# Handing one stage over to the next: waits for placed rows, a last store and constants moved past the barrier

### Which function is being tuned?

```python
x = x + gelu(layernorm(x) @ w1 + b1) @ w2 + b2          # end of the first layer
...
q = einsum('oc,bct->bot', Wq, x) + bq                   # x: (8, 256, 512)
k = einsum('oc,bct->bot', Wk, kv) + bk
v = einsum('oc,bct->bot', Wv, kv) + bv
attn = softmax(where(kv_mask, einsum('bhqd,bhdk->bhqk', q * scale, k), -inf))   # 16 heads, d = 16
mean = einsum('bhqk,bhkd->bhqd', attn, v)
std = sqrt(relu(einsum('bhqk,bhkd->bhqd', attn, v * v) - mean * mean))
out = (masked_instance_norm(x) * std + mean) * mask
```

### What was edited?

SyncE no longer waits, at the end of the first block, for the placed rows and the last store, but only for the values (`vv_made`). The placed rows count on two semaphores, one for each half, which live on into the style stage: PE waits there for half 0 and the constant rows ahead of its first pair, and for half 1 ahead of its ninth step of pairs. The six constant rows are now issued between the two halves. The last store counts on a semaphore of its own, which SyncE waits for in the style stage behind the loads of batch 1. PE waits for the identity only ahead of its first transposition, and for `place` ahead of batch 0; DVE makes the signs `minus_odd` ahead of their first use.

```diff
--- before.py
+++ after.py
@@ -985,6 +985,7 @@
         g_hi_made, g_lo_made = sem("g_hi_made"), sem("g_lo_made")
         o_added, res_biased, x_made = sem("o_added"), sem("res_biased"), sem("x_made")
         ident_made = attn.ident_made
+        self.last_stored = last_stored = nc.alloc_semaphore(f"{name}_last_stored")
 
 
     def load_constants(sp):
@@ -1031,9 +1032,10 @@
         style.load(sp)
         step(B - 1, last=True)
         style.rows(sp)
-        store(sp, B - 1)
-        sp.wait_ge(stored, DMA * B)
-        style.all_placed(sp)
+
+        sp.wait_ge(x_made, NT * B)
+        sp.dma_start(x_out[B - 1].rearrange("(j p) d -> p j d", p=P), x_res[:, :, :]).then_inc(last_stored, DMA)
+        style.values_made(sp)
 
 
     def make_rstd(pool, b):
@@ -1371,7 +1373,11 @@
     c_lo_made, x_lo_made = sem("c_lo_made"), sem("x_lo_made")
     key_made, ones_made = sem("key_made"), sem("ones_made")
     projected, qk_hi_made, qk_lo_made = sem("projected"), sem("qk_hi_made"), sem("qk_lo_made")
-    rows_written, placed = [sem(f"rows_written{n}") for n in range(4)], sem("placed")
+    rows_written = [sem(f"rows_written{n}") for n in range(4)]
+
+    self.placed = placed = [nc.alloc_semaphore(f"{name}_in_placed{t}") for t in range(2)]
+    self.placed_by = (10 * DMA, 4 * DMA)
+    self.last_stored = mlp.last_stored
     v_made, vv_made = sem("v_made"), sem("vv_made")
 
     ORDER = ("k0", "k1", "q0", "q1", "v0", "v1")
@@ -1411,26 +1417,28 @@
         sp.wait_ge(mlp.h_summed, mlp.m_all * (B - 1) + 6)
         for written in rows_written:
             sp.wait_ge(written, 2 * DMA)
-        for t in range(2):
+        def place(t):
             for kind in range(2):
                 src = self.qk_rows[kind, t].rearrange("p r t -> (p r) t").rearrange(
                     "(j e x) t -> e x j t", e=2, x=3 * D)
                 for e in range(2):
                     sp.dma_start((q_stack, k_stack)[kind][64 * e:64 * e + 3 * D, 0, 4 * t:4 * t + 4, :]
-                                 .bitcast(F32), src[e]).then_inc(placed, DMA)
+                                 .bitcast(F32), src[e]).then_inc(placed[t], DMA)
+
+        place(0)
         sp.wait_ge(key_made, 1)
         sp.wait_ge(ones_made, 1)
         for e in range(2):
             row = 64 * e + 3 * D
             sp.dma_start(k_stack[row:row + 1, 0, :, :].bitcast(F32),
-                         key_row[:, :].bitcast(F32).unsqueeze(1).to_broadcast([1, NB, T])).then_inc(placed, DMA)
+                         key_row[:, :].bitcast(F32).unsqueeze(1).to_broadcast([1, NB, T])).then_inc(placed[0], DMA)
             sp.dma_start(q_stack[row:row + 1, 0, :, :].bitcast(F32),
-                         ones_row[0:1, :].unsqueeze(1).to_broadcast([1, NB, T])).then_inc(placed, DMA)
+                         ones_row[0:1, :].unsqueeze(1).to_broadcast([1, NB, T])).then_inc(placed[0], DMA)
             sp.dma_start(k_stack[row + 1:row + 3, 0, :, :].bitcast(F32),
-                         ones_row[:, :].unsqueeze(1).to_broadcast([2, NB, T])).then_inc(placed, DMA)
-
-    def all_placed(sp):
-        sp.wait_ge(placed, 14 * DMA)
+                         ones_row[:, :].unsqueeze(1).to_broadcast([2, NB, T])).then_inc(placed[0], DMA)
+        place(1)
+
+    def values_made(sp):
         sp.wait_ge(vv_made, 1)
 
 
@@ -1535,7 +1543,7 @@
                     m += 1
         ins.then_inc(projected, 1)
 
-    self.load, self.rows, self.all_placed = load, rows, all_placed
+    self.load, self.rows, self.values_made = load, rows, values_made
     self.round_c, self.round_x, self.square_v = round_c, round_x, square_v
     self.round_w, self.round_qk = round_w, round_qk
     self.split_w, self.split_c, self.split_x = split_w, split_c, split_x
@@ -1622,7 +1630,7 @@
         return (len(PRE) + MID[key]) % 2
 
     with ExitStack() as ctx:
-        sems = []
+        sems = [*made.placed, made.last_stored]
 
         sb = Gaps(nc, name, made.taken, SB_END)
 
@@ -1813,6 +1821,7 @@
                 load_xc(1, 0)
                 load_xc(1, 1)
                 load_keep(1)
+                sp.wait_ge(made.last_stored, DMA)
                 sp.wait_ge(ones_made, 1)
                 for e in range(2):
                     row = 64 * e + 3 * D
@@ -2187,6 +2196,11 @@
                 def split_max(b, s):
                     half = MAXES[s]
                     n = 2 * (b + 1 - half) + half
+                    if isinstance(n, int) and n < 1:
+                        dve.wait_ge(ident_made, 3)
+                        nc.vector.tensor_reduce(minus_odd[:, :], ident[0:2 * HT, 1:2 * HT:2], axis=AX.X,
+                                                op=ALU.add, negate=True).then_inc(odd_made, 1)
+                        dve.wait_ge(odd_made, 1)
                     dve.wait_ge(max_hi_made, n + 1)
                     if not (isinstance(n, int) and n < 1):
                         dve.wait_ge(max_written, DMA * n)
@@ -2282,11 +2296,6 @@
                     dve.wait_ge(styled, B + t)
                     nc.vector.tensor_tensor(xf[:, t, :], xf[:, t, :], mean[:, t, :], ALU.add
                                             ).then_inc(finished, 1)
-
-                dve.wait_ge(ident_made, 3)
-                nc.vector.tensor_reduce(minus_odd[:, :], ident[0:2 * HT, 1:2 * HT:2], axis=AX.X,
-                                        op=ALU.add, negate=True).then_inc(odd_made, 1)
-                dve.wait_ge(odd_made, 1)
 
                 def step(b, par, kind="mid", first=False, second=False, tail=0):
                     late = kind != "pre" and not first
@@ -2391,7 +2400,9 @@
                     n, p = (b + 1, 1 - par) if s >= LAG else (b, par)
                     j, t = m // 2, 2 * (m % 2) + i
                     if m % 8 == 0 and i == 0:
-                        if not (isinstance(n, int) and n < 1):
+                        if isinstance(n, int) and n < 1:
+                            pe.wait_ge(made.placed[m // 8], made.placed_by[m // 8])
+                        else:
                             pe.wait_ge(stacked[m // 8], 4 * DMA * n)
                             if m == 0:
                                 pe.wait_ge(mask_placed, 2 * DMA * n)
@@ -2405,6 +2416,8 @@
 
                 def turn_max(b, s):
                     half = MAXES[s]
+                    if isinstance(b, int) and b < 0:
+                        pe.wait_ge(ident_made, 3)
                     pe.wait_ge(mx2_made, 2 * (b + 1 - half) + half + 1)
                     wait_half(b, (s, "max"))
                     for i in range(TB):
@@ -2450,9 +2463,6 @@
                     if i == 1 and is_sum:
                         ins.then_inc(weighed, 1)
 
-                pe.wait_ge(ident_made, 3)
-                pe.wait_ge(ones_made, 2 + GROUPS)
-
                 def step(b, par, kind="mid", first=False):
                     for s in range(STEPS):
                         def weigh_part(is_sum):
@@ -2480,6 +2490,7 @@
                                 project(b, key)
 
                 step(-1, 1, "pre")
+                pe.wait_ge(ones_made, 2 + GROUPS)
                 pe.wait_ge(ones_placed, 4 * DMA)
                 step(0, 0, first=True)
                 with pe.Fori(0, (B - 2) // 2) as i:
```

### What does the profiler show before the change?

One profiled execution on the slowest core, in us unless ns is written; L12 is line 12 of the kernel. 1 busy time (PEld: TensorE's weight loads), 2 busy tenths in 40 slices (PEclk: granted clock), 3 DMA queues, 4 the chain that ended last, 5 costly groups with the idle time before them and its releaser, 6 DMA issues. The chain is left out here.

```text
span 1817.6 us, 32721 instructions
## 1 busy us (share of the span) xinstructions
PE 1610.0 (89%) x11072; PEld 1111.4 (61%) x11072; DVE 1169.2 (64%) x2301; ACT 965.8 (53%) x2062; POOL 322.3 (18%) x336
## 2 busy tenths in 40 slices
PE   5889999989899999779999999948999899899993
PEld 5777777777777777668888888823333333323320
DVE  5777777798888888764222222347787777768762
ACT  3666666676666666552111111204576566666674
POOL 3011111121111111112222222210121302212112
PEclk9899999999999999979999999967999999999997
DMA  6344444465444444522111012263465466546511
GB/s 214 72 101 102 105 104 103 114 165 141 113 120 117 117 119 107 158 106 87 36 36 35 35 35 67 93 122 100 126 155 145 116 167 137 139 125 168 120 58 60
DMA packets 139761, 197.30 MB, mean 109 GB/s; under 512 B 20432, under 2 KB 72280, under 8 KB 139640
## 3 DMA queue, kind: packets, MB, share of 16 engines
q1 hardware_dynamic: 134280, 181.05, 38.4%
q0 software_dynamic: 3024, 10.23, 1.8%
q10 hardware_dynamic: 2336, 4.46, 0.7%
HBM read 93.75 MB, written 42.73 MB: 75 GB/s over the span
## 5 line engine op out<-in xcount | busy, mean ns | idle before, releaser
L2171 DVE TENSOR_REDUCE style_mx<-style_ps_a 128x2 f32<-128x1024 f32 x256 | 308.7, 1221 | 54.3 <-PE style_ps_a L2400 52.3
L2013 ACT ACTIVATE style_probs<-style_ps_s 128x1024 f32<-128x1024 f32 x256 | 261.4, 1021 | 137.8 <-PE style_ps_s L2424 120.8
L453 ACT ACTIVATE attn_sc<-attn_sc,attn_neg_max 128x256 f32<-128x256 f32 x512 | 254.3, 503 | 79.5 <-DVE attn_neg_max L614 78.3
L614 DVE CUSTOM_DVE_ANT_0 attn_sc<-attn_sc,attn_mask_add 128x256 f32<-128x256 f32 x512 | 210.8, 467 | 18.4 <-DVE attn_sc L603 0.2
L1183 DVE TENSOR_TENSOR mlp_g_lo<-mlp_g,mlp_g_hi 128x512 fp32r<-128x512 f32 x64 | 53.9, 842 | 261.3 <-POOL mlp_g_hi L1071 261.3
L1132 ACT ACTIVATE mlp_g<-mlp_ps_h,mlp_b_col 128x256 f32<-128x256 f32 x128 | 53.7, 471 | 289.0 <-PE mlp_ps_h L1249 289.0
L463 ACT ACTIVATE attn_probs_t<-attn_ps_t 128x1024 f32<-128x1024 f32 x128 | 130.8, 1022 | 138.8 <-PE attn_ps_t L829 138.6
L2424 PEld LDWEIGHTS style_ps_s<-style_q_stack,style_k_stack 51*128 51x128 f32 x512 | 48.7, 186 | 237.2 <-ACT style_probs L2013 204.6
L2424 PE MATMUL style_ps_s<-style_q_stack,style_k_stack 51*128 51x512 f32 x512 | 130.4, 506 | 37.2 <-ACT style_probs L2013 24.9
L829 PE MATMUL attn_ps_t<-attn_ident,attn_sc 128*128 128x128 f32 x1024 | 140.3, 282 | 23.8 <-ACT attn_probs_t L463 23.8
L603 DVE TENSOR_TENSOR attn_sc<-attn_ps_s,attn_mask_mul 128x1024 f32<-128x1024 f32 x128 | 155.6, 1216 | 0.1
(11 more groups left out here) (211 smaller groups left out, 3462.6 us busy)
## 6 DMA issues: line engine op xcount, KB each, us to landing
attn_q_stack<-attn_qk_hi SPq DMA_DIRECT2D x256, 64.0 KB, 2.0
attn_k_stack<-attn_qk_hi SPq DMA_DIRECT2D x240, 64.0 KB, 2.0
style_qk_rows<-style_qk_hi SPq DMA_DIRECT2D x28, 512.0 KB, 3.0
style_q_stack<-style_qk_rows SPq DMA_DIRECT2D x32, 384.0 KB, 6.7
style_k_stack<-style_qk_rows SPq DMA_DIRECT2D x32, 384.0 KB, 9.4
attn_q_stack<-attn_qk_lo SPq DMA_DIRECT2D x128, 64.0 KB, 2.0
x<-attn_x_res SPq DMA_DIRECT2D x16, 512.0 KB, 3.0
attn_k_stack<-attn_qk_lo SPq DMA_DIRECT2D x120, 64.0 KB, 2.0
```

What stands on the lines that cost most here:

```text
L453: nc.scalar.activation(sc[:, u % NS, h, t, :], sc[:, u % NS, h, t, :], ACT.Exp, bias=neg_max[:, u % NS, h, t:t + 1], scale=-1.0, accum_out ...
L614: nc.vector.tensor_tensor_reduce(out=sc[:, s, h, t, :], in0=sc[:, s, h, t, :], in1=mask_add[:, t, :], scale=-1.0, scalar=3e38, op0=ALU.add ...
L2013: nc.scalar.activation(probs[:, hg % 2, 2 * m:2 * m + 2, i, :], ps_s[:, :, :], ACT.Exp, scale=SCALE).then_inc(exped, 1)
L2171: nc.vector.tensor_reduce(mx[:, 2 * (m % 2) + i, m // 2 % 4::4], ps_a[:, half_of(b, key), :, :], axis=AX.X, op=ALU.max).then_inc(turn_read, 1)
```

### How long did it take before?

| | |
|---|---|
| time, median of 3 | 1819.24 us (1817.93 to 1825.03) |
| profiled execution, its own time | 1819.37 us |
| its span in the trace | 1817.6 us |
| PE busy | 1610.0 us (89%) |
| DVE busy | 1169.2 us (64%) |
| ACT busy | 965.8 us (53%) |
| POOL busy | 322.3 us (18%) |
| mean granted clock of PE | 0.957 of full speed |

### What did the forecast say?

The store's landing was taken to bound the hand-over, then batch 1's mask: 13 us if all counted (1806 us), about 6 us kept, so 1813 us, between 1806 and 1818.5; chances 0.30 faster by over 0.5%, 0.64 within, 0.06 slower.

### Did it help?

Change in run time: -0.40%.

| | before | after |
|---|---|---|
| time, median of 20 runs each | 1819.26 us (1813.58 to 1826.06) | 1813.19 us (1807.18 to 1819.51) |
| ratio to before | | 0.9960, 95% interval 0.9950 to 0.9971 |
| profiled execution, span | 1817.6 us | 1810.5 us |
| mean granted clock of PE | 0.957 | 0.961 |

The changed kernel is faster by 0.4%: 6.1 us by the medians, 7.3 us by the ratio, 5.3 to 9.1 us by its interval. A ratio is taken over all runs and is not the quotient of the two medians.

The account below looks back on a forecast made before the run.

Parts of the forecast that it names:

- What held the start: Hand-over to the style stage: the MLP's last store, queued behind the placed rows, lands at about 1206.1 us and ends the wait.
- Where the start would go: Style stage begins about 1.6 us after POOL's squares, at 1196.1 us instead of 1207.73 us, 11.6 us earlier.
- What has landed by then: At the new stage start, about 1196.1 us, half the placed rows and the constants should have landed.
- What takes the start's gain back: After four maxima DVE, there at about 1201.7 us, needs batch 1's mask, queued behind the store and both 512 KB loads.
- When the mask lands: Store lands near 1206 us, 1 MB more takes at least 2.5 us; mask at about 1208.7 us, its row before at 1214.77.
- How much is lost at the mask: DVE's wait for batch 1's mask leaves a gain of about 6 us of the 13 us at the start.
- The sum: Whole kernel: about 6 us gained at the mask row, everything later shifting with it, giving 1813 us.
- The identity's 1.6 us: PE's start no longer waits for the identity (1207.73 to 1209.33 us), taking another 1.6 us off it.
- The other side: PE's early start and stop for the mask keep its clock low well into batch 0, costing 12 us: about 1825 us; slower 0.06.

### Why the prediction came out

The kernel took 1813.19 us where 1813 us was forecast, 6.1 us less than before. The main cause is as forecast: SyncE no longer holds the barrier between the two stages until the placed rows and the last store of the MLP have landed. With only these waits put back, the style stage started 14.5 us after the store's issue instead of 7.2 us, and the time was 1816.67 us, 0.9986 of before (interval 0.9970 to 1.0002), against 0.9960 (0.9950 to 0.9971) for the whole change. The steps, one by one:

- **What held the start.** It was said that the queue held it and that the store's landing ended the wait. The trace of before agrees: the store landed at 1206.1 us and SyncE went on. But SyncE's wait for the placed rows had ended only 1.0 us earlier, which the forecast did not say: taking away the store's wait alone would have gained about 1 us. The run with both put back shows that the two together held the start.
- **Where the start would go: missed.** It was put at 1196.1 us, 1.6 us after POOL's last operation, by the distance that lay between the store's landing and the start before. The start came at 1198.84 us. The 1.6 us were true for SyncE as the last to arrive; with POOL as the last one, its drain (the instruction at the barrier that ends when the engine has finished) of 4.72 us counts, which ends 2.8 us after the operation of 1.89 us that it covers. With the multiplication on DVE (and the mask row moved as well) the stage started 3.2 us sooner than with the mask row moved alone.
- **What has landed by then.** Half the rows and the constants were expected to have landed at about 1196.1 us, 4.3 us after the store's issue. In the kernel with the multiplication on DVE, PE did wait for the last constant row, until 4.7 us after the issue. In the changed kernel, which starts later, PE did not wait for it.
- **What takes the start's gain back.** It was said that DVE's mask row of batch 1, an operation behind its first four maxima, would have to wait, since its load stands in the queue behind the store and 1 MB of loads. The profile after has that wait, 2.61 us on the mask's DMA, and with the row moved six steps later DVE ran on without it and the first projection of batch 1, PE's first matmul on that batch's `x`, came 3.1 us sooner.
- **When the mask lands: 1.8 us off.** Forecast 1208.7 us, seen 1206.94 us. The 2.5 us behind the store were right (2.4 us measured), but the store landed at 1204.5 us instead of 1206.1 us. From issue to landing it took between 12.6 and 14.3 us in six traces, in no order that goes with the edits, so this is a spread that one trace of before could not show.
- **How much is lost at the mask: mis-sized.** The earlier start was put at 13 us, of which DVE would lose 7 us standing still; it stood still for 2.61 us. PE began 2.8 us later than thought and the mask came 1.8 us sooner. Neither error reached the sum at full size: the late start was hidden under the wait for the mask, and only the mask's landing set the shift.
- **The sum.** Forecast 6 us; the traces have 7.63 us at the mask row, 7.53 us at the first projection of batch 1 and 7.1 us in the span, the medians 6.1 us. The shift of everything behind by what the mask row gains held. The 1.5 us by which the traces exceed the forecast are mostly the sooner landing; that the medians agree with the forecast to 0.2 us is luck, as the ratio of 0.9960 stands for 7.3 us, like the traces.
- **The identity's 1.6 us.** They were counted into PE's start and not into the sum. With the identity waited for at the start again PE began 1.56 us later, and DVE still waited 1.95 us for the mask: they were not what bounded the time.
- **The other side, a clock that stays low, did not happen.** The granted clock was 0.69 in the window from 1230 to 1240 us and 1.00 in the next three of 10 us, where it had been 0.72 from 1240 to 1250 us and 1.00 in the next two.

On the queue the Trainium skill says, in DMA: Bandwidth & Descriptors, Queues, rings and completion order, that each DMA engine takes its descriptors in ring order and that completion is nevertheless not first-in first-out for one issuing engine. The trace agrees with the first part: the context load took 7.8 us behind the store instead of 4.6 us. On the second, the mask was used at 1206.94 us and the load issued ahead of it landed at about 1207.1 us, which fits but is too close to show it. With the identity waited for again, the mask was used at 1210.61 us and the load ahead of it landed 0.4 us later, at 1201.97 + 9.0 = 1211.0 us, which agrees.

In the changed kernel PE waited for no placed rows once the stage had begun: the waits ahead of its first pairs name only the barrier and DVE. The last placed row landed at 1189.96 + 13.3 = 1203.3 us, before the ninth pair, which needs its half (1210.81 us), but 4.4 us after PE had begun. So the wait in two halves counts: had PE waited for both at its start, DVE's first four maxima would have ended near 1203.3 + 0.84 + 4.62 = 1208.7 us, about 1.8 us behind the mask's landing. This is an estimate from the rows of the changed kernel (PE to the first maximum 0.84 us, four maxima 4.62 us); such a kernel was not run.

### What carries over to other kernels?

When a wait at the end of a stage is taken away, look for the next arrival at that barrier by the end of each engine's drain, not of its last operation. Then look for the first load of the next stage that any engine needs: it joins the queue that the wait used to empty. Here what needs it was put later in program order, and that one line was worth 3.1 us at the first projection, where the whole hand-over gained 7.5; putting the load ahead of the large ones is the other way, which was not run. A short wait at the start of a stage, for an identity or a constant, is worth little as long as a later wait on the same chain ends at a fixed time.

### What was not expected of the hardware?

- POOL's drain at the barrier ended 2.8 us after the end of its last operation, whichever that was: 4.72 to 4.73 us behind the multiplication of 1.89 us in five traces, 3.44 us behind a rounding of 0.62 us in the sixth. DVE's drain behind the same multiplication took 1.27 us for an operation of 1.23 us. How much of POOL's is work after the recorded end, spans on POOL being rough, can't be told from these traces; that the barrier waits for it can.
- The landing of one 512 KB store behind the same bytes in the same queue varied from 12.6 to 14.3 us between traces.
- In the kernel with SyncE's wait put back, DVE's mask row took 1.20 us instead of 0.41 us. It started at 1213.89 us, while POOL rounded the context (1.05 us from 1213.77 us), and ended 0.3 us after that. With the identity waited for again the row took 0.51 us: it started at 1210.61 us, also while POOL rounded, and ended 0.3 us after POOL's operation did. The Trainium skill, SBUF — State Buffer, SBUF: two separate sides, describes a port pair that DVE and GpSimd lock for a whole instruction, a DVE operation only in a two-port mode or with two inputs in SBUF. Both rows look like that, but no run here isolates it or shows in which mode the row ran.
